# Scores in the values' tile shape, values placed in seven transfers, ScalarE copying two query tiles' scores

## The chip, the cores and the metric

One core of a Trainium2 chip. The metric is the device time in microseconds of one execution, the median of several runs.

## The reference

One transformer block on x of 4 batches x 1024 tokens x 128 channels, all float32. A layer norm with a modulation, attention with 16 heads of 64 dimensions and a relative bias, then a second norm and a gated feed-forward in which weights and activations are quantised in blocks of 16.

```python
rel = jnp.arange(t)[None, :] - jnp.arange(t)[:, None] + (t - 1)
bias = rel_bias[rel]                      # 255 rows: an index past the end takes the last
scores = jnp.einsum('bhid,bhjd->bhij', q, k) * scale + bias
attn = jax.nn.softmax(scores, axis=-1)
out = jnp.einsum('bhij,bhjd->bhid', attn, v)
x = x + ga * (out.transpose(0, 2, 1, 3).reshape(b, t, h * dh) @ w_out.T)
```

With 1024 tokens and 255 bias rows, every key of the query tiles 0 to 5 (128 queries each) takes the same last bias, which softmax does not see; only tiles 6 and 7 have keys with another bias.

## The kernel before, in words

After a preparation of some 40 us, attention runs over 32 units (8 pairs of heads x 4 batches), then comes the feed-forward. The heads of a pair are called a = 0 and 1. A unit has 16 steps, one a query tile of 128 queries by 1024 keys: steps 0 to 7 are head 0, steps 8 to 15 head 1. Each engine has its own queue, written out by hand step by step (`slot(u, s)` in each engine's function); the units 1 to 28 are a loop. TensorE's queue works on even steps only: it scores tiles s and s + 1 and then takes the pieces and values that the tables `PIECES` and `PV_STEPS` give for that step.

- *Scores* (L841, TensorE): a tile is two halves of 512 keys, each one matmul on 64 rows and all 128 columns of the array; the two halves lie on different rows and run side by side. The weights are the queries (`q_set`), the moving data the keys (`k_set`), which are laid out so by DMA. A float32 matmul shows as two instructions. The results go to one of two slots of PSUM, `s_ps`, by the step's parity.
- *Add and minimum* (L729, VectorE): adds the bias strip to the slot, negates, writes `scores` (a ring of four in SBUF) and the row's minimum `low`. Only then may the slot be scored again.
- *Exponential* (L696, ScalarE) in place, with the row sum. *Transpose* (L739, VectorE) of 32x32 blocks into `p_turned`, two steps after the add.
- *Values* (L859, TensorE): once a head has its 8 tiles, its run of 32 key blocks is multiplied by `v_set`, on 32-row by 64-column parts of the array, eight of them (four row quarters, two sides), in three blocks of 5, 13 and 18 to 32, at steps 2, 4, 6 (head 1 of the unit before) and 10, 12, 14 (head 0). Results lie in the lower halves of the four banks of `o_ps`. ScalarE then copies them to `o_t` (L701).
- *Pieces*: v (L809), q and k of the next unit (L826) and y, the output projection (L819), two to four at a step, written to the upper halves of the banks of `o_ps` (two regions), evicted by ScalarE to `v_stage`, `stage` and `y_out` (L676, L668, L681). GpSimd scales y and adds it to x (L604, L607).
- *Placing* (SyncE, one DMA queue in order, L530 to L568): for each unit the hidden state is copied to `h_unit`; then for each head two transfers of queries (64 rows x 4 KB) and two of keys (64 rows x 2 KB), which wait that the unit before has scored that head; then 16 transfers a head of 32 rows x 2 KB into `v_set`, which wait that the values run before has ended (`pv_done`).
- In the last units the second norm of earlier batches (`LN2_...` steps) is added to VectorE's, ScalarE's and GpSimd's queues; the last batch's follows attention.

Of the kernel before, what the change touches and what calls it, by code (L numbers as in the profile page):

```python
# [48 lines left out]
EXP_LAG = 1  # L49
# [4 lines left out]
RUN_COLS = QT * QUAD  # L54


PV_STEPS = {2: (1, 0, 5), 4: (1, 5, 18), 6: (1, 18, 32), 10: (0, 0, 5), 12: (0, 5, 18), 14: (0, 18, 32)}

PIECES = ((0, "v", 0, 0), (0, "v", 1, 0), (0, "q", 0, 1), (2, "y", 0, -1), (2, "y", 1, -1),
          (8, "q", 1, 1), (8, "k", 0, 1), (8, "k", 1, 1), (10, "y", 2, -1), (10, "y", 3, -1))  # L60
FIRST_PIECES = (("q", 0), ("q", 1), ("k", 0), ("k", 1))

EVICT_STEP = {("v", 0): 0, ("v", 1): 1, ("q", 0): 1, ("y", 0): 2, ("y", 1): 2, ("q", 1): 8, ("k", 0): 9, ("k", 1): 9,
              ("y", 2): 10, ("y", 3): 10}
O_STEP = {7: 1, 15: 0}
INVERT_STEP = {2: 1, 10: 0}
DRAIN = 12
# [25 lines left out]
def exists(u, what, offset):  # L93

    if what == "y":
        return not (isinstance(u, int) and u + offset < 0)
    return not (isinstance(u, int) and u + offset >= UNITS)


def pieces_of(u):  # L100

    listed = [p for p in PIECES if exists(u, p[1], p[3])]
    if isinstance(u, int) and u == UNITS - 1:
        listed += [(STEPS + t, what, i, 0) for t, what, i, offset in PIECES if what == "y"]
    return listed


def pieces_before(u):

    if isinstance(u, int) and u == 0:  # L110
        return len(FIRST_PIECES)
    return len(FIRST_PIECES) + len(pieces_of(0)) + len(PIECES) * (u - 1)


def region_of(u, place):

    start = pieces_before(u) if isinstance(u, int) else pieces_before(1)
    return (start + place) % 2


def pieces_at(u, s):

    return [(place, what, i, u + offset) for place, (t, what, i, offset) in enumerate(pieces_of(u)) if t == s]


def pieces_until(u, what, i):

    return 1 + [p[1:3] for p in pieces_of(u)].index((what, i))


def evictions_at(u, s):

    listed = []
    for place, (t, what, i, offset) in enumerate(pieces_of(u)):
        late = EVICT_STEP[what, i] + (STEPS if t >= STEPS else 0)
        if late == s:
            listed.append((place, what, i, u + offset))
    return listed
# [22 lines left out]

def run_at(u, s, steps):

    t = s % STEPS
    if t not in steps:
        return None
# [4 lines left out]
    if s >= STEPS and run == 0:  # L171
        return None
    return run, 2 * (u if run == 0 or s >= STEPS else u - 1) + run

# [295 lines left out]
def attention(nc, wqkv_t, wout_t, corners, sb, ln2, clamp):  # L470
    with ExitStack() as ctx:
# [10 lines left out]
        wout_gated = sbuf("wout_gated", [P, 2 * 2 * D])  # L482
# [10 lines left out]
        q_set = [sbuf(f"q_set{a}", [P, T]) for a in range(2)]  # L493
        k_set = [sbuf(f"k_set{a}", [P, HALF]) for a in range(2)]
        v_set = [sbuf(f"v_set{a}", [P, QUADS, QT, DH]) for a in range(2)]

        s_ps = ctx.enter_context(nc.psum_tensor("s_ps", [P, 2, T], F32))
        o_ps = ctx.enter_context(nc.psum_tensor("o_ps", [P, QUADS, 512], F32))
        regions = [o_ps[:, 2 * r:2 * r + 2, RUN_COLS:2 * RUN_COLS] for r in range(2)]
# [14 lines left out]
        v_placed = [sem(f"v_placed{a}") for a in range(2)]  # L514
        scored = sem("scored")
# [12 lines left out]
        with nc.Block() as block:  # L528

            @block.sync  # L530
            def _(sync):
# [13 lines left out]
                def place_v(n, a):  # L545
# [3 lines left out]
                    if not (isinstance(n, int) and n == 0):  # L549
                        sync.wait_ge(pv_done, 2 * n - 1 + a)  # L550
# [828 lines left out]
```

## Time and profile before

| | us |
|---|---|
| median of 3 runs | 1562.62 (1562.42 to 1562.63) |
| profiled execution | 1561.68 |
| its span, first to last instruction | 1559.9 |
| TensorE busy | 1455.5 |
| VectorE busy | 1392.4 |
| ScalarE busy | 933.4 |
| GpSimd busy | 516.7 |
| one unit in the middle | 41.59 |

The span runs from the first to the last instruction of the core; the execution's own time holds 1.8 us more. The mean granted clock of TensorE was 0.969 of full speed, and full through the middle of attention. Attention lasts from about 50 to 1400 us; from 98.5 to 1262.6 us the transposes of one unit begin 41.59 us after those of the unit before, so this stretch is read from one unit. Busy times say how full an engine is; which engine sets the pace is read from the waits and from the starts in order of time.

### The profile page before, as it was taken

Reading aid. Unit: us, or ns where it says so; the run is one execution under the profiler, and the core shown is the slowest. Engines: PE = TensorE matmul, PEld = TensorE weight load, DVE = VectorE, ACT = ScalarE, POOL = GpSimd, SP = SyncE. Lnnn points to the kernel's source line nnn. Section 1 sums busy time; section 2 is a strip of 40 time slices with the busy share of each in tenths; the row PEclk is TensorE's granted clock in tenths of the full one; section 3 lists DMA queues with packets and bytes.
Section 4 is the critical chain, followed back from the end, with each engine's and each line's share of the span. In section 5 each row is a group of like instructions: output and inputs, shape, how many; then the busy total and the mean of one; then the engine's idle time right before and its main releaser. Section 6 shows DMA issues by size and latency. Waiting matters only on the chain. (4 is left out here: it accounts for less than half of the span.)

```text
span 1559.9 us, 52409 instructions
## 1 busy us (share of the span) xinstructions
PE 1455.5 (93%) x20997; PEld 897.5 (58%) x20997; DVE 1392.4 (89%) x1971; ACT 933.4 (60%) x1555; POOL 516.7 (33%) x490
## 2 busy tenths in 40 slices
PE   6799999999999999999999999999999999874677
PEld 3356656566666565665665656666656565552565
DVE  7599999999999999999999999999999999997996
ACT  4466666666666666666666666666666666652342
POOL 4312232223222322123222322232223322456865
PEclk8799999999999999999999999999999999997897
DMA  6444444444444443444444444444444444410000
GB/s 191 110 102 102 109 118 105 100 106 111 104 108 103 104 104 92 94 109 107 101 104 113 116 101 100 106 114 108 100 98 106 100 96 93 99 29 1 7 20 28
DMA packets 90237, 148.95 MB, mean 95 GB/s; under 512 B 22208, under 2 KB 35712, under 8 KB 90192
## 3 DMA queue, kind: packets, MB, share of 16 engines
q1 hardware_dynamic: 88208, 143.43, 39.0%
q0 software_dynamic: 1840, 4.52, 0.9%
q8 instruction: 28, 0.46, 0.1%
q10 hardware_dynamic: 144, 0.39, 0.1%
q14 instruction: 17, 0.14, 0.0%
HBM read 9.85 MB, written 4.19 MB: 9 GB/s over the span
## 5 line engine op out<-in xcount | busy, mean ns | idle before, releaser
L696 ACT ACTIVATE scores<-scores,low 128x1024 f32<-128x1024 f32 x512 | 587.5, 1148 | 301.0 <-DVE low L729 301.0
L729 DVE CUSTOM_DVE_ANT_0 scores<-s_ps,strip 128x1024 f32<-128x1024 f32 x512 | 619.1, 1209 | 131.3 <-PE s_ps L841 118.0
L739 DVE STREAM_TRANSPOSE p_turned<-scores 128x1024 f32<-128x1024 f32 x512 | 634.9, 1240 | 0.0
L841 PE MATMUL s_ps<-k_set,q_set 64*128 64x512 f32 x2048 | 534.3, 629 | 14.2 <-DVE low L729 7.4
L859 PE MATMUL o_ps<-p_turned,v_set 32*64 32x256 f32 x16384 | 517.6, 380 | 11.5 <-ACT y_out L681 11.5
L859 PEld LDWEIGHTS o_ps<-p_turned,v_set 32*64 32x64 f32 x16384 | 372.0, 132 | 214.1 <-issue 110.8
L604 POOL TENSOR_TENSOR y_out<-y_out,row_inv 128x512 f32<-128x512 f32 x128 | 133.1, 1040 | 725.9 <-ACT y_out L681 725.9
L841 PEld LDWEIGHTS s_ps<-k_set,q_set 64*128 64x128 f32 x2048 | 172.6, 188 | 216.2 <-issue 130.9
L607 POOL TENSOR_TENSOR x_sb<-x_sb,y_out 128x512 f32<-128x512 f32 x128 | 164.5, 1285 | 10.1
L819 PEld LDWEIGHTS o_ps<-wout_gated,o_t 128*128 128x128 f32 x1024 | 119.1, 191 | 50.2 <-issue 47.2
L826 PE MATMUL o_ps<-hT,w_pair 128*128 (+1 forms) x512 | 130.0, 397 | 7.6 <-issue 6.0
L819 PE MATMUL o_ps<-wout_gated,o_t 128*128 (+1 forms) x1024 | 131.2, 281 | 2.4 <-issue 2.4
L701 ACT ACTIVATE o_t<-o_ps 128x1024 f32<-128x1024 f32 x64 | 65.6, 1024 | 98.7 <-PE o_ps L859 98.7
L826 PEld LDWEIGHTS o_ps<-hT,w_pair 128*128 128x128 f32 x512 | 89.3, 189 | 52.4 <-issue 35.3
L681 ACT ACTIVATE y_out<-o_ps 128x512 f32<-128x512 f32 x128 | 76.0, 597 | 35.7 <-PE o_ps L819 35.3
L696 ACT ACTIVATION_READ_ACCUMULATOR scores<-scores,low 128x1 f32 x512 | 97.0, 189 | 0.0
L668 ACT ACTIVATE stage<-o_ps 128x512 f32<-128x512 f32 x128 | 72.7, 594 | 27.2 <-PE o_ps L826 26.6
L809 PEld LDWEIGHTS o_ps<-w_pair,h_unit 128*128 128x128 f32 x512 | 60.4, 194 | 25.0 <-issue 22.7
L809 PE MATMUL o_ps<-w_pair,h_unit 128*128 128x128 f32 x512 | 66.5, 284 | 0.0
L676 ACT ACTIVATE v_stage<-o_ps 128x512 f32<-128x512 f32 x64 | 37.9, 592 | 40.0 <-PE o_ps L809 40.0
L1297 PE MATMUL hid_ps<-ident,hid_q 128*128 128x128 f32 (+1 forms) x96 | 17.6, 333 | 30.0 <-DVE hid_q L1244 12.1
L729 DVE DVE_READ_ACCUMULATOR2_ANT low<- 128x1 f32 x512 | 42.5, 83 | 0.0
(115 smaller groups left out, 715.5 us busy)
## 6 DMA issues: line engine op xcount, KB each, us to landing
v_set<-v_stage SPq DMA_DIRECT2D x1024, 64.0 KB, 2.0
q_set<-stage SPq DMA_DIRECT2D x128, 256.0 KB, 3.7
h_unit<-hT SPq DMA_DIRECT2D x32, 512.0 KB, 3.3
k_set<-stage SPq DMA_DIRECT2D x128, 128.0 KB, 3.7
x_sb<-x_in SPq DMA_DIRECT2D x4, 512.0 KB, 6.9
corner_up<-bias_t SPq DMA_DIRECT2D x1, 2048.0 KB, 10.1
corners<-corner SPq DMA_DIRECT2D x1, 2048.0 KB, 7.5
strip<-corners POOLq DMA_DIRECT2D x16, 128.0 KB, 2.9
```

The lines of the kernel that those rows point to most:

```text
L604: nc.gpsimd.tensor_tensor(y, y, inverse, ALU.mult).then_inc(y_order, 1)
L607: nc.gpsimd.tensor_tensor(tiles, tiles, y, ALU.add).then_inc(added, 1)
L668: nc.scalar.activation(stage[:, 0 if what == "q" else 1, i * HALF:(i + 1) * HALF].rearrange("p (r c) -> p r c", r=2), region, ACT.Copy, sc ...
L681: nc.scalar.activation(y_out[:, i % 2, :].rearrange("p (r c) -> p r c", r=2), region, ACT.Copy).then_inc(y_copied, 1)
L696: nc.scalar.activation(scores[:, r, :], scores[:, r, :], ACT.Exp, scale=-1.0, bias=low[:, r:r + 1], accum_out=row_sum[:, i:i + 1]).then_in ...
L729: nc.vector.tensor_tensor_reduce(out=scores[:, r, :], in0=s_ps[:, s % 2, :], in1=strip[a][:, first:first + T], scale=-1.0, scalar=BIG, op0 ...
L739: nc.vector.transpose(p_turned[:, run, i % QT, :], scores[:, i % SCORE_RING, :]).then_inc(turned, 1)
L809: last = nc.tensor.matmul(out, h_unit[:, kt * P:(kt + 1) * P], w_pair[:, 2, :].rearrange("p (a d) -> p a d", a=2), start=True, stop=True)
L819: last = nc.tensor.matmul(region[:, k // 2, (k % 2) * D:(k % 2 + 1) * D], o_t[:, t, :], wout_gated[:, bass.ds(ring, D)], start=True, stop= ...
L826: last = nc.tensor.matmul(region[:, r, :], w_pair[:, ("q", "k").index(what), :], hT[:, bass.ds((n % B) * T + i * HALF + r * RUN_COLS, RUN_ ...
L841: last = nc.tensor.matmul(s_ps[:, t % 2, h * HALF:(h + 1) * HALF], q_set[a][rows, qt * P:(qt + 1) * P], k_set[a][rows, :], start=True, sto ...
L859: last = nc.tensor.matmul(o_ps[DH * side:DH * side + DH, quad, 0:RUN_COLS], v_set[a][rows, block_of_tile, kt, :], p_turned[rows, a, :, key ...
```

## The change

- The scores of two query tiles are computed together on the values' 32-row by 64-column parts of the array: tile s on the row quarters 0 and 1 (one for each half of the keys), tile s + 1 on the quarters 2 and 3, queries 0 to 63 and 64 to 127 on the two column sides. The 64 dimensions are summed in two steps of 32 (`dims`). 16 float32 matmuls a pair in place of 4. The four last ones of a tile each count `scored[slot]` up.
- `q_set` and `k_set` are laid out for it: 8 transfers of queries (32 rows, four runs of 512 bytes each) and 8 of keys (32 rows x 2 KB) for each head, 32 a unit in place of 8. Queries may go before the keys are staged.
- `v_set` is one tile for both heads; for each of four rotations by 32 rows it holds a copy of `v_stage`, rows and heads together. Seven transfers of 128, 96, 32, 64, 64, 32 and 96 rows x 4 KB in place of 32. They wait until both values runs of the unit before have ended.
- Pieces take whole banks of `o_ps` (512 columns), no longer beside a values run. Values runs go in two blocks of 7 and 9 pairs of key blocks, at steps 4, 6 and 12, 14; the last run in one, at step 18. Queries of the next unit move from step 0 to step 8, its second key piece to step 10. Each matmul that ends one of the eight parts of a run counts `pv_done` up.
- VectorE takes two tiles, then transposes two tiles in one instruction. ScalarE works in double steps: `o_t`, copy, exponential, evictions, exponential.
- Query tiles 3 and 5 of each head (`COPIED`): ScalarE copies the scores from PSUM to `scores` without the bias, and VectorE takes the negated maximum from there with a reduction. The exponential has scale 1 for them.
- `wout_gated` is single; GpSimd gates it after the unit's last residual. The second norm's steps move by one.

```diff
-EXP_LAG = 1
+SLOTS = 2
...
+COPIED = (3,5,)
+
+PV_STEPS = {4: (1, 0, 7), 6: (1, 7, 16), 12: (0, 0, 7), 14: (0, 7, 16)}
+
+PIECES = ((0, "v", 0, 0, 0), (0, "v", 1, 1, 0), (2, "y", 0, 2, -1), (2, "y", 1, 3, -1),
+          (8, "q", 0, 0, 1), (8, "q", 1, 1, 1), (8, "k", 0, 2, 1),
+          (10, "k", 1, 0, 1), (10, "y", 2, 1, -1), (10, "y", 3, 3, -1))
...
 def place_qk(n, a):
+    for what in range(2):
+        for side in range(2):
+            if a == 0:
+                count = 4 * n + (2 if what == 0 else 3 + side)
+                if what == 1 or side == 0:
+                    sync.wait_ge(qk_staged, count)
...
+            for quad in (range(2 * side, 2 * side + 2) if what == 0 else range(side, QUADS, 2)):
+                for dims in range(2):
+                    rows = slice(DH * a + QUAD * dims, DH * a + QUAD * dims + QUAD)
+                    own = slice(QUAD * quad, QUAD * quad + QUAD)
...
 def place_v(n):
+    sync.wait_ge(v_staged, 2 * n + 2)
...
+        sync.wait_ge(pv_done, 8 * 2 * n)
+    for turn in range(QUADS):
+        edge = QUAD * turn
+        sync.dma_start(v_set[edge:P, turn, :, :, :],
+                       v_stage[0:P - edge, :, :, :]).then_inc(v_placed, 16)
+        if turn > 0:
+            sync.dma_start(v_set[0:edge, turn, :, :, :],
+                           v_stage[P - edge:P, :, :, :]).then_inc(v_placed, 16)
...
+def double(u, s):
+    run = output_at(u, s)
+    if run is not None:
+        act.wait_ge(pv_done, 8 * run + 8)
...
+    if s < STEPS and copied_by_act(u, s + 1):
+        g = STEPS * u + s + 1
+        r = (s + 1) % SCORE_RING
+        act.wait_ge(scored[(s + 1) % SLOTS], 4 * (QT * u + s // 2) + 4)
+        if live(u, s + 1 - SCORE_RING):
+            act.wait_ge(turned, g - SCORE_RING + 1)
+        nc.scalar.activation(scores[:, r, :], s_ps[:, (s + 1) % SLOTS, :], ACT.Copy).then_inc(copied, 1)
+    if s < STEPS:
+        exponential(u, s)
+    for piece in pieces_at(u, s):
+        evict(*piece)
+    if s < STEPS:
+        exponential(u, s + 1)
...
+def smallest(u, s):
+    if copied_by_act(u, s):
+        r = s % SCORE_RING
+        dve.wait_ge(copied, copies(u, s))
+        nc.vector.tensor_reduce(low[:, r:r + 1], scores[:, r, :], axis=AX.X, op=ALU.max,
+                                negate=True).then_inc(largest, 1)
+        return
...
+def turn(u, i):
...
+    dve.wait_ge(exped, STEPS * u + i + 2)
...
+    nc.vector.transpose(p_turned[:, run, i % QT:i % QT + 2, :].rearrange("p s k -> p (s k)"),
+                        scores[:, i % SCORE_RING:i % SCORE_RING + 2, :].rearrange("p s k -> p (s k)")
+                        ).then_inc(turned, 2)
...
+if s % 2 == 0:
+    if s < STEPS:
+        smallest(u, s)
+        smallest(u, s + 1)
+    turn(u, s - T_LAG)
...
+def score(u, s):
+    a = s // QT
+    if s % QT == 0:
+        pe.wait_ge(qk_placed[a], 256 * u + 256)
+    for dims in range(2):
+        for t in (s, s + 1):
+            if dims == 0 and live(u, t - SLOTS):
...
+                if copied_by_act(unit, before):
+                    pe.wait_ge(copied, copies(unit, before))
+                else:
+                    pe.wait_ge(biased, summed(unit, before))
+            for half in range(2):
+                quad = 2 * (t % 2) + half
+                rows = slice(QUAD * quad, QUAD * quad + QUAD)
+                for side in range(2):
+                    at = t % QT // 2 * P + DH * side
+                    last = nc.tensor.matmul(
+                        s_ps[DH * side:DH * side + DH, t % SLOTS, half * HALF:(half + 1) * HALF],
+                        q_set[a][rows, dims, at:at + DH], k_set[a][rows, dims, :],
+                        start=(dims == 0), stop=(dims == 1))
+                    if dims == 1:
+                        last.then_inc(scored[t % SLOTS], 1)
...
 def multiply(u, s, a, n):
+    first, end = (0, KEY_BLOCKS // 2) if s == LAST_PV else PV_STEPS[s][1:]
...
+        evicted(u, s)
+    for i in range(first, end):
+        for side in range(2):
+            block_of_tile, kt = divmod(2 * i + side, QT)
...
+                if i == KEY_BLOCKS // 2 - 1:
+                    last.then_inc(pv_done, 1)
```

## Rows read from the trace of the kernel before

**Rows 1.** The page, part 1: busy time, share of the span, instructions of each engine.

```profile
PE 1455.5 (93%) x20997; PEld 897.5 (58%) x20997; DVE 1392.4 (89%) x1971; ACT 933.4 (60%) x1555; POOL 516.7 (33%) x490
```

**Rows 2.** Stretches: us; busy PE, PEld, DVE, ACT, POOL; clock, DMA share, GB/s.

```profile
60.40:98.50 38.10, 33.91 (x360) 17.45 (x361) 36.91 (x50) 24.68 (x42) 4.31 (x5) 0.91 0.50 115
...
680.80:722.40 41.60, 41.39 (x643) 25.30 (x642) 37.77 (x53) 26.66 (x45) 14.33 (x16) 1.00 0.46 110
...
1304.90:1352.20 47.30, 42.82 (x640) 25.05 (x636) 47.06 (x84) 29.87 (x49) 20.27 (x16) 0.96 0.40 93
1352.20:1400.00 47.80, 36.38 (x632) 22.10 (x640) 46.60 (x85) 26.33 (x43) 25.61 (x20) 0.90 0.17 39
```

**Rows 3.** Waits in that middle unit: total us, times, longest.

```profile
DVE scores L729 <- PE s_ps L841: 4.0, 8, 0.6
...
PEld s_ps L841 <- DVE low L729: 1.9, 5, 0.4
...
PEld o_ps L859 <- ACT y_out L681: 1.5, 2, 0.8
```

**Rows 4.** TensorE in order of time, one unit: start us, us, then the instructions.

```profile
673.06 1.99 PE L841 MATMUL s_ps<-k_set,q_set 64*128 64x512 f32 x8
...
678.29 1.13 PE L841 MATMUL s_ps<-k_set,q_set 64*128 64x512 f32 x4
679.35 2.05 PE L819 MATMUL o_ps<-wout_gated,o_t 128*128 x16
681.34 1.13 PE L841 MATMUL s_ps<-k_set,q_set 64*128 64x512 f32 x4
682.39 1.52 PE L859 MATMUL o_ps<-p_turned,v_set 32*64 32x256 f32 x40
683.85 1.99 PE L841 MATMUL s_ps<-k_set,q_set 64*128 64x512 f32 x8
685.77 3.25 PE L859 MATMUL o_ps<-p_turned,v_set 32*64 32x256 f32 x104
688.95 1.99 PE L841 MATMUL s_ps<-k_set,q_set 64*128 64x512 f32 x8
690.87 3.28 PE L859 MATMUL o_ps<-p_turned,v_set 32*64 32x256 f32 x112
694.07 1.99 PE L841 MATMUL s_ps<-k_set,q_set 64*128 64x512 f32 x8
...
714.65 1.99 PE L841 MATMUL s_ps<-k_set,q_set 64*128 64x512 f32 x8
```

**Rows 5.** VectorE in order of time, same unit.

```profile
705.75 1.22 DVE L729 CUSTOM_DVE_ANT_0 scores<-s_ps,strip 128x1024 f32<-128x1024 f32 x1
...
706.90 1.24 DVE L739 STREAM_TRANSPOSE p_turned<-scores 128x1024 f32<-128x1024 f32 x1
708.07 1.19 DVE L729 CUSTOM_DVE_ANT_0 scores<-s_ps,strip 128x1024 f32<-128x1024 f32 x1
```

**Rows 6.** Groups of instructions by line: count, busy us, mean ns, idle before.

```profile
L701 ACT ACTIVATE o_t<-o_ps 128x1024 f32<-128x1024 f32 x64 | 65.6, 1024 | 98.7 <-PE o_ps L859 98.7
...
L1251 DVE TENSOR_REDUCE hid_scale<-hid 128x44 f32<-128x704 f32 (+1 forms) x16 | 14.0, 876 | 0.1
...
L979 DVE TENSOR_REDUCE scale<-hT 128x32 f32<-128x512 f32 x8 | 5.1, 660 | 4.9 <-POOL hT L968 4.9
```

**Rows 7.** DMA issues of the page (KB, us to landing), then SyncE's queue in time.

```profile
v_set<-v_stage SPq DMA_DIRECT2D x1024, 64.0 KB, 2.0
...
h_unit<-hT SPq DMA_DIRECT2D x32, 512.0 KB, 3.3
...
678.68 25.57 SPq L553 DMA_DIRECT2D v_set<-v_stage  x32
...
705.66 1.16 SPq L539 DMA_DIRECT2D q_set<-stage  x2
706.88 2.39 SPq L542 DMA_DIRECT2D k_set<-stage  x2
```

More of the change, by code:

```diff
@@ L111, in pieces_before, with written @@
         return len(FIRST_PIECES)
[L112 to L138, printed above, removed]
+    none_yet = sum(1 for p in PIECES if p[4] < 0)
+    return len(FIRST_PIECES) - none_yet + len(PIECES) * u
+def written(u, what, i):
+    return pieces_before(u) + 1 + [p[1:3] for p in PIECES if p[4] >= 0 or u > 0].index((what, i))
 def units(engine, slot, drain):
@@ L170, in run_at, with copied_by_act, copies, summed @@
         return None
-    if s >= STEPS and run == 0:
+    if s >= STEPS and run == 0 or s >= LAST_PV and steps is PV_STEPS:
         return None
     return run, 2 * (u if run == 0 or s >= STEPS else u - 1) + run
+def copied_by_act(u, s):
+    return s % QT in COPIED
+def copies(u, s):
+    return 2 * len(COPIED) * u + sum(1 for t in range(s + 1) if copied_by_act(u, t))
+def summed(u, s):
+    return (STEPS - 2 * len(COPIED)) * u + sum(1 for t in range(s + 1) if not copied_by_act(u, t))
 def ln2_batch(u, s, when):
@@ L513, in attention @@
         qk_placed = [sem(f"qk_placed{a}") for a in range(2)]
-        v_placed = [sem(f"v_placed{a}") for a in range(2)]
-        scored = sem("scored")
+        v_placed = sem("v_placed")
+        scored = [sem(f"scored{slot}") for slot in range(SLOTS)]
         biased = sem("biased")
+        copied = sem("copied")
+        largest = sem("largest")
         exped = sem("exped")
@@ L780, in _, with write @@
             def _(pe):
[L781 to L801 removed]
+                def write(what, i, bank, n):
                     if what == "v":
@@ L853, in multiply @@
-                    for j in range(first, end):
-                        block_of_tile, kt = divmod(j, QT)
-                        key = kt * P + block_of_tile * QUAD
-                        side = j % 2
-                        for quad in range(QUADS):
-                            rows = slice(QUAD * quad, QUAD * quad + QUAD)
-                            last = nc.tensor.matmul(
-                                o_ps[DH * side:DH * side + DH, quad, 0:RUN_COLS],
-                                v_set[a][rows, block_of_tile, kt, :],
-                                p_turned[rows, a, :, key:key + QUAD],
-                                start=(j < 2), stop=(j >= KEY_BLOCKS - 2))
```

313 lines of the change are left out of this document (140 added, 173 removed).

## The prediction

> **What bounds the kernel now.** I read the page first. TensorE is busy 93% of the span and VectorE 89% [rows 1], so either may be the bound. The stretches decide it [rows 2]: in a middle unit of 41.60 us TensorE is busy 41.39 and VectorE 37.77, ScalarE 26.66. In the last two stretches, where the second norm's work lies in VectorE's queue, VectorE is busy 47.06 of 47.30 and 46.60 of 47.80. The waits of the middle unit [rows 3] agree: VectorE waits 4.0 us for scores, a weight load of TensorE 1.9 us for VectorE and 1.5 us for an eviction, and those loads mostly lie under running matmuls. So the units up to 1262 us, of equal length, go at TensorE's pace, and the last ones at VectorE's.
>
> TensorE's order of work shows what its 41.59 us are [rows 4] (the same block starts at 673.06 and 714.65). A lone query tile of scores takes 1.05 us from start to start (678.29, 681.34), a pair 1.92 (683.85, 688.95). The slope is 0.87 a tile: two passes of 0.43 with two matmuls side by side. What is left is 0.18. A values block of 40, 104 or 112 matmuls takes 1.46, 3.18 and 3.20. Eight matmuls run side by side, and a block with an odd number of key blocks ends with two half-filled passes: 6, 14 and 14 passes, 0.215 each, again with 0.17 left. So each change from one shape of matmul to another costs 0.17 to 0.19. The waste is at the changes, not in the streams.
>
> A sentence beside it: the Trainium skill (TensorEngine Tiling (Array Packing), Key Properties) says that changing the tiling mode drains TensorE while changing the tile does not; by that, the trace agrees at 0.18 us a change, and the sum below would be the same from the rows alone.
>
> **The change, part by part.**
>
> *TensorE.* Scores go from 64x128 to the values' 32x64 shape: 32 matmuls a pair in place of 8, eight at a time instead of two, each with half the rows, so four passes of 512 columns either way. No row shows such a score. From below it is 4 x 0.43 = 1.72 us a pair (the values' passes at eight at a time cost 0.215 for 256 columns, the same rate); from above the present 1.92, with the switch still paid. I take 1.72 plus a switch only where the neighbour has another shape. Changes of shape per half unit now: scores-pieces-scores-y-scores-values-scores-values-scores-values-scores, 10. After: scores-pieces-scores-pieces-scores, 4, as scores and values are one shape. Saved: 12 x 0.18 = 2.2 us a unit. Values blocks become 7 and 9 whole pairs (14 and 18 passes, 32 a run) instead of 34: 2 runs x 2 x 0.215 = 0.86 us. Queries and keys as 512 columns instead of 2 x 256 are the same passes. Together 3.1 us: TensorE alone 41.6 - 3.1 = 38.5 us.
>
> *VectorE.* The add-and-minimum takes 1.15 us start to start, a transpose 1.16 [rows 5]. Transposes are joined by twos. Two reductions give 0.88 us for 704 elements and 0.66 for 512 [rows 6], a fixed part near 0.08, so I take 2 x 1.16 - 0.08 = 2.24 for the joined one. A maximum of 1024 elements by those rows is 1.24 long and, with the overlap of its neighbours, about 1.16: replacing four adds saves nothing. Beside 16 x 2.31 the 37.77 us of [rows 2] hold at most 0.8 of small work; I keep 0.3 on the path. Sum: 12 x 1.15 + 4 x 1.16 + 8 x 2.24 + 0.3 = 36.7 us, still below TensorE.
>
> *ScalarE.* Four copies a unit, 128x1024 out of PSUM, at 1.02 each [rows 6]: 26.7 + 4.1 = 30.8 of some 39 us; covered. What they give is early release: the slot of tile 3 or 5 is free 1.1 us after its scores, not 2.3. If ScalarE is late, TensorE and VectorE's maximum wait for it.
>
> *The coupling.* Both slots of a pair must be read before the next pair is scored, and VectorE's joined transpose (2.24) lies behind them. A VectorE slot is 2.30 + 2.24 = 4.54. With A the end of a pair's scores, TensorE then has pieces (v or y 1.8, from the 1.99 of a y block less a change [rows 4]; a query or key piece two passes, 0.86; so q q k 2.6, k y y 2.7) or values (14 x 0.215 = 3.0, 18 x 0.215 = 3.9), then 1.72 of scores, and 0.18 at each change. First half: the v pieces end at A+2.0, but the second slot is read at A+2.4 and the next scores end at A+4.4; from there the copies let TensorE run ahead: y and scores end at 8.3, values 11.3, scores 13.1, values 17.0, scores 18.8, with 0.1 for gaps 18.9. VectorE needs 4 x 4.54 + 0.15 = 18.3. Second half, TensorE unbroken: 2.6 + 1.7 + 2.7 + 1.7 + 3.0 + 1.7 + 3.9 + 1.7 + 4 x 0.18 = 19.7, and 0.4 for gaps at its waits: 20.1. ScalarE has three evictions in each of two slots and its copy of tile 13 comes near 11.3; VectorE then waits some 0.9 us, but is through the last pair at 17 when TensorE asks at 18.4. **Unit 39.0 us.**
>
> *SyncE's queue.* Behind the end of the previous values run (its wait moves: v_set is one tile for both heads) stand 7 value transfers, the unit's hidden-state copy, 16 transfers of queries and keys for head 0; the next unit's first scores wait for the last one. Today 32 value issues last 25.57 us with one wait inside, 0.63 us each without it [rows 7] (and 64 KB lands 2.0 us after its issue). The two new 32-partition kinds are priced so, though keys today take 2.39 us for two, behind 512 KB of queries. 7 x 0.63 + 1.2 + 0.8 + 16 x 0.63 + 0.4, the last landing 1.4 us after its 0.63: 18.3 us. Head-room: 2 MB of values at the 213 GB/s of [rows 7] (768 KB from 705.66 to 709.27) is 9.8 us, at the rate between a landing of 64 KB in 2.0 and 512 KB in 3.3 (344 GB/s) 6.1 us. That can hold the issues back by up to 1.5 us or so: 18.3 to 19.8. TensorE gives it 1.7 + 18.4 = 20.1 us. Hidden, with 0.3 to 1.8 to spare. The values themselves are wanted 11.3 us after that wait ends (scores 1.7, then 9.6 to the values) and land after 7.5 to 11. Head 1's 16 transfers start after the last scores and are wanted a half unit later; hidden.
>
> *Ends.* At the start the first scores wait for 16 transfers, 16 x 0.63 + 1.4 = 11.5 us, instead of 4, some 3.6 of issue and 2 of landing [rows 7]; the queries may leave 1 to 2 us before the keys are staged: +4. The first unit, 38.1 us now, is mostly VectorE's: -1. The stretches at VectorE's pace save 0.6 us each from joined transposes, less new waits: -2. GpSimd's gating moves behind the last residual, with half a unit to spare: nothing.
>
> **Sum.** 28 unit periods x (41.6 - 39.0) = -73; +4 -1 -2: -72. The profiled execution took 1561.7 us around its span of 1559.9; the median of the runs is 1562.6. 1562.6 - 72 = **1490 us**.
>
> **The rivals.** (1) *The transfer queue becomes the bound, slower than before.* For: keys are issued at up to 1.2 us today. Against: these stand behind larger transfers. At 1.2 us for 16, the chain is 18.3 + 9.1 = 27.4, 7.3 over its cover: 29 x 7.3 = 212 us on top, 1702. It decides where the loss passes 2.5 us a unit, a mean issue of 0.63 + (2.5 + 1.8)/16 = 0.90. Chance 0.08; that it takes back 0.5 to 2 us a unit (1505 to 1548) 0.12. (2) *Scores in eight tiles run slower than 0.43 a pass*, say 1.92 a pair: 8 x 0.2 x 29 = +46, 1536. Against: the values blocks hold the rate. 0.10. (3) *Handshakes*: VectorE and TensorE wait in turn, each half near 19.8: unit 40.2, 29 x 1.2 = +35, 1525. For: 4.0 us of VectorE's waits today would grow. 0.10. (4) *Everything hides*: TensorE alone, 38.2 to 38.5 a unit, 1467 to 1476. 0.12. (5) *Completion signals*: eight matmuls of each pair, and eight of each run, now count a semaphore up, where one did. If TensorE were held for them as for one more change of shape, 0.18 us [rows 4], at 8 pairs and 2 runs, it costs 1.8 a unit, 29 x 1.8 = +52, 1542; 0.04. The Trainium skill (TensorE: Matmul & The Clock Gate, The cost: per-tile semaphore tail) says increments serialise at about 26 ns each, an estimate of 0.18 us for seven more; no row here shows it. (6) *The change does not do what it says*, the array still treating scores and values as two shapes: 8 changes a unit stay, 8 x 0.18 = 1.4, +42, 1532, counted with (2); all of the gain eaten by some wait, no change: 0.02.
>
> **How the numbers follow.** The forecast has 0.42, with a range of its own of 1478 to 1507. The range from 1466 takes in (4), to 1545 most of (1), (2), (3) and (5). Leaving out rival 1's slower end, the 0.2% (3 us) that a measurement can tell from no change holds 0.02. Slower: 0.09. Faster: 0.89.
>
> **What would show it.** Right: a period near 39; scores starting 1.72 apart from values blocks, values blocks of 112 and 144 matmuls at 3.0 and 3.9; the switch of 0.18 only beside pieces; VectorE waiting for scores 2 us a unit. Wrong: a wait of the first scores for DMA k_set or q_set, issues over 0.7 us; TensorE waiting for ScalarE's copies; score pairs over 1.8 us. The prediction fails if a unit's chain through SyncE exceeds 20.1 us.

## The result and the profile after

The changed kernel takes 1517.49 us (median of 4 runs, 1513.77 to 1519.38), the kernel before 1562.52 beside it (1560.77 to 1562.63): 0.9711 of the time, interval 0.9691 to 0.9732. It is faster by 45 us where 72 were forecast; the time lies in the range of 1466 to 1545.

The page of the changed kernel, part 1 and groups of part 5 and 6; they answer to [rows 1], [rows 6] and the transfers of [rows 7]:

```profile
PE 1386.5 (91%) x26885; PEld 921.5 (61%) x26885; DVE 1360.3 (90%) x1587; ACT 1029.6 (68%) x1683; POOL 517.3 (34%) x490
...
L787 DVE STREAM_TRANSPOSE p_turned<-scores 128x2048 f32<-128x2048 f32 x256 | 589.8, 2304 | 0.0
...
L762 DVE TENSOR_REDUCE low<-scores 128x1 f32<-128x1024 f32 x128 | 155.8, 1217 | 1.5 <-ACT scores L743 1.4
...
L743 ACT ACTIVATE scores<-s_ps 128x1024 f32<-128x1024 f32 x128 | 131.3, 1025 | 4.7 <-DVE p_turned L787 2.6
...
k_set<-stage SPq DMA_DIRECT2D x512, 64.0 KB, 2.0
```

TensorE lost 69 us of busy time and VectorE 32, and both are still about 90% full. So the share of busy time again doesn't say who sets the pace.

Stretches of the changed kernel, columns as in [rows 2]; the first two units, then one in the middle:

```profile
64.00:106.10 42.10, 36.55 (x555) 18.89 (x547) 36.85 (x39) 27.10 (x44) 0.00 (x0) 0.88 0.47 113
106.10:149.10 43.00, 40.20 (x832) 26.62 (x824) 36.84 (x39) 29.60 (x49) 10.03 (x10) 0.96 0.47 114
665.50:705.30 39.80, 39.14 (x832) 26.10 (x824) 36.97 (x40) 29.66 (x49) 13.26 (x14) 1.00 0.51 127
```

The middle unit takes 39.8 us where [rows 2] had 41.6. TensorE is idle for 0.66 of them now, where it was idle for 0.21. By the starts of each unit's first transpose, the 42.3 us between the spans (1559.9 and 1517.6) divide so:

| place | before | after | measured | forecast |
|---|---|---|---|---|
| first transpose begins | 60.4 | 64.0 | +3.6 | +4 |
| first period | 38.1 | 42.1 | +4.0 | -1 |
| second period | 41.6 | 43.1 | +1.5 | -2.6 |
| the next 27 periods | 1122.5 | 1072.5 | -50.0 | -70 |
| the last two periods and the rest | 297.3 | 296.0 | -1.3 | -2 |

So 20 of the missing us lie in 27 equal units (39.72 instead of 39.0), and 9 in the first two.

TensorE in the middle unit, changed kernel, in order of time, to be read against [rows 4]:

```profile
671.58 4.13 PE L914 MATMUL o_ps<-p_turned,v 32*64 32x256 f32 x144
675.47 1.97 PE L895 MATMUL s_ps<-k_set,q_set 32*64 32x512 f32 x32
677.93 2.84 PE L859 MATMUL o_ps<-hT,w_pair 128*128 x6 [0.50 <-ACT o_t L733]
680.70 1.97 PE L895 MATMUL s_ps<-k_set,q_set 32*64 32x512 f32 x32
...
687.21 3.27 PE L914 MATMUL o_ps<-p_turned,v 32*64 32x256 f32 x112
690.23 1.97 PE L895 MATMUL s_ps<-k_set,q_set 32*64 32x512 f32 x32
691.95 4.13 PE L914 MATMUL o_ps<-p_turned,v 32*64 32x256 f32 x144
695.87 2.06 PE L895 MATMUL s_ps<-k_set,q_set 32*64 32x512 f32 x32
...
706.54 3.28 PE L914 MATMUL o_ps<-p_turned,v 32*64 32x256 f32 x112 [0.16 <-ACT y_out L702]
...
715.21 1.97 PE L895 MATMUL s_ps<-k_set,q_set 32*64 32x512 f32 x32
```

Scores to values is 1.72 us (690.23 to 691.95), the values blocks take 3.02 and 3.92 (687.21 to 690.23, 691.95 to 695.87): the streams cost what they were forecast to. The pair of scores behind the v pieces is not in these lines: it lasts from 699.85 to 702.42, 2.57 us to the next start where another pair before pieces takes 1.90 (720.44 to 722.34), since VectorE has not yet read the second slot. The profile counts that as busy time. What is new are the waits for ScalarE, 0.50 and 0.16 us. The first half lasts from 695.87 to 715.21, 19.34 us for a forecast 18.9, the second from 675.47 to 695.87, 20.40 for 20.1.

VectorE in that first half, changed kernel, to be read against [rows 5]:

```profile
700.40 2.31 DVE L787 STREAM_TRANSPOSE p_turned<-scores 128x2048 f32<-128x2048 f32 x1
703.00 1.23 DVE L774 CUSTOM_DVE_ANT_0 scores<-s_ps,strip 128x1024 f32<-128x1024 f32 x1 [0.29 <-DVE p_turned L787]
...
705.29 2.30 DVE L787 STREAM_TRANSPOSE p_turned<-scores 128x2048 f32<-128x2048 f32 x1
707.51 0.16 DVE L803 RECIPROCAL row_inv<-row_sum 128x8 f32<-128x8 f32 x1
707.89 1.22 DVE L774 CUSTOM_DVE_ANT_0 scores<-s_ps,strip 128x1024 f32<-128x1024 f32 x1 [0.21 <-issue]
...
712.77 1.23 DVE L774 CUSTOM_DVE_ANT_0 scores<-s_ps,strip 128x1024 f32<-128x1024 f32 x1 [0.30 <-DVE p_turned L787]
```

The adds that open a slot begin at 703.00, 707.89, 712.77 (and 698.11): a slot is 4.89 us, not 4.54. VectorE waits for itself. Without a wait the joined transpose is followed after 2.22 us (705.29 to 707.51), as priced; the add that comes next begins 2.60 after it (700.40 to 703.00). That add writes one of the four places of `scores`, and with two tiles in each step it is a place that the joined transpose is just reading. The joined transposes themselves never stood waiting (idle time before them 0.0 in the page's line L787), so it is not that they wait for two exponentials at once. The waits of the whole run, VectorE's and TensorE's, give it 35.8 us:

```profile
DVE scores L774 <- PE s_ps L895: 67.0, 62, 21.6
DVE scores L774 <- DVE p_turned L787: 35.8, 124, 0.3
```

```profile
PE s_ps L895 <- DMA k_set<-stage: 15.2, 3, 11.0
PE o_ps L859 <- ACT o_t L733: 14.2, 29, 0.5
...
PE o_ps L914 <- ACT y_out L702: 6.3, 32, 0.8
```

29 waits of 0.5 us: every unit has the 0.50 of the timeline. VectorE is later at the end of the first half, so are the exponential and `o_t` behind it, and the query pieces need `o_t` out of their banks.

SyncE's queue, changed kernel, in the middle and in the second unit, to be read against [rows 7]:

```profile
675.95 1.16 SPq L575 DMA_DIRECT2D v<-v_stage  x2
...
682.42 0.52 SPq L584 DMA_DIRECT2D h_unit<-hT  x1
683.32 5.37 SPq L561 DMA_DIRECT2D q_set<-stage  x8
688.89 5.07 SPq L564 DMA_DIRECT2D k_set<-stage  x8
```

```profile
123.81 6.33 SPq L561 DMA_DIRECT2D q_set<-stage  x8
130.34 6.82 SPq L564 DMA_DIRECT2D k_set<-stage  x8
```

In the middle the last key issue ends at 693.96. Its landing is an estimate: 2.0 us from issue to landing by the page's line for `k_set`, less the 0.6 of the issue itself, so 1.4 later, 695.4. The first scores start at 695.87. Some 0.5 us to spare, the low end of the 0.3 to 1.8. In the second unit the same 16 issues take 13.3 us instead of 10.6, and the first scores do wait for them:

```profile
138.74 3.19 PE L895 MATMUL s_ps<-k_set,q_set 32*64 32x512 f32 x32 [2.13 <-DMA k_set<-stage]
```

This pair also takes 3.19 us instead of 1.97: after the wait the granted clock is 0.51 of full speed from 139.5 to 143.0.

### The profile page after: what moved, and what is told of

Its sections match the earlier page's. It is cut to its first block and busy times, and to the rows that moved or that the text cites. A ratio compares the mean times of both kernels' runs of the same rounds, so it can differ in the third digit from the quotient of the medians.

```text
span 1517.6 us, 64442 instructions
## 1 busy us (share of the span) xinstructions
PE 1386.5 (91%) x26885; PEld 921.5 (61%) x26885; DVE 1360.3 (90%) x1587; ACT 1029.6 (68%) x1683; POOL 517.3 (34%) x490
## 5 line engine op out<-in xcount | busy, mean ns | idle before, releaser
L787 DVE STREAM_TRANSPOSE p_turned<-scores 128x2048 f32<-128x2048 f32 x256 | 589.8, 2304 | 0.0
L774 DVE CUSTOM_DVE_ANT_0 scores<-s_ps,strip 128x1024 f32<-128x1024 f32 x384 | 460.0, 1223 | 116.8 <-PE s_ps L895 67.0
L895 PE MATMUL s_ps<-k_set,q_set 32*64 32x512 f32 x8192 | 537.8, 602 | 27.2 <-DMA k_set<-stage 15.2
L914 PE MATMUL o_ps<-p_turned,v 32*64 32x256 f32 x16384 | 477.0, 376 | 6.3 <-ACT y_out L702 6.3
L914 PEld LDWEIGHTS o_ps<-p_turned,v 32*64 32x64 f32 x16384 | 419.7, 132 | 96.1 <-issue 52.9
L895 PEld LDWEIGHTS s_ps<-k_set,q_set 32*64 32x64 f32 x8192 | 192.7, 132 | 214.0 <-issue 137.6
L762 DVE TENSOR_REDUCE low<-scores 128x1 f32<-128x1024 f32 x128 | 155.8, 1217 | 1.5 <-ACT scores L743 1.4
L854 PE MATMUL o_ps<-wout_gated,o_t 128*128 128x128 f32 x1024 | 129.9, 281 | 6.0 <-ACT o_t L733 6.0
L743 ACT ACTIVATE scores<-s_ps 128x1024 f32<-128x1024 f32 x128 | 131.3, 1025 | 4.7 <-DVE p_turned L787 2.6
L859 PEld LDWEIGHTS o_ps<-hT,w_pair 128*128 128x128 f32 x256 | 44.2, 192 | 101.2 <-issue 74.9
```

Source lines behind the costliest of these rows:

```text
L743: nc.scalar.activation(scores[:, r, :], s_ps[:, (s + 1) % SLOTS, :], ACT.Copy).then_inc(copied, 1)
L762: nc.vector.tensor_reduce(low[:, r:r + 1], scores[:, r, :], axis=AX.X, op=ALU.max, negate=True).then_inc(largest, 1)
L774: nc.vector.tensor_tensor_reduce(out=scores[:, r, :], in0=s_ps[:, s % SLOTS, :], in1=strip[a][:, first:first + T], scale=-1.0, scalar=BIG, ...
L787: nc.vector.transpose(p_turned[:, run, i % QT:i % QT + 2, :].rearrange("p s k -> p (s k)"), scores[:, i % SCORE_RING:i % SCORE_RING + 2, : ...
L854: last = nc.tensor.matmul(o_ps[:, bank, k * D:(k + 1) * D], o_t[:, (i % 2) * GROUP + k, :], wout_gated[:, a * D:(a + 1) * D], start=True, ...
L859: last = nc.tensor.matmul(o_ps[:, bank, :], w_pair[:, ("q", "k").index(what), :], hT[:, bass.ds((n % B) * T + i * HALF, HALF)], start=True ...
```

## The experiments

Each was timed in 4 runs beside the kernel before; ratios are to that kernel. A period is the time from one unit's first transpose to the next one's in the middle. Of each edit the main lines are shown; counts in other engines' waits that follow from it change with it.

**two_turns.** The changed kernel with the joined transpose as two again.

```diff
-nc.vector.transpose(p_turned[:, run, i % QT:i % QT + 2, :].rearrange("p s k -> p (s k)"),
-                    scores[:, i % SCORE_RING:i % SCORE_RING + 2, :].rearrange("p s k -> p (s k)")
-                    ).then_inc(turned, 2)
+for t in (i, i + 1):
+    nc.vector.transpose(p_turned[:, run, t % QT, :], scores[:, t % SCORE_RING, :]).then_inc(turned, 1)
```

> The changed kernel with its joined transpose of two tiles issued as two transposes of one tile each, as the kernel before had them. Theory A (ring wait): in the changed kernel VectorE's next add writes the ring place that the joined transpose in front of it has just read, so it waits for that transpose to drain, 0.29 us in each of 8 slots (slot 4.89 us where I had 4.54). With two instructions the add writes the place of the first one, done 1.2 us earlier, and the wait goes: slot 1.15 + 1.15 + 2 x 1.16 = 4.62, VectorE 37.3 us a unit, TensorE the bound again: period 38.7 to 39.1 instead of 39.71, and 1517 falls by 17 to 28 us to about 1495. Theory B (the wait is a fixed price of an add behind a transpose, or TensorE bounds the unit anyway): period 39.7 and no change, or slower by the 0.08 a slot that joining saves.

1502.81 us (1498.04 to 1504.46), ratio 0.9615 [0.9593, 0.9638]: 15 us less than the changed kernel with one more instruction a pair of tiles, a little less than the 17 to 28 of theory A. The period is 39.25 in the mean. The wait for `p_turned` and the one for `o_t` are gone. TensorE now waits for something else, 19 times instead of 3 (its timeline, then its waits of the whole run):

```profile
722.62 2.06 PE L895 MATMUL s_ps<-k_set,q_set 32*64 32x512 f32 x32 [0.41 <-DMA k_set<-stage]
```

```profile
PE s_ps L895 <- DMA k_set<-stage: 20.3, 19, 11.0
```

Periods spread from 38.94 to 39.64 where they had been within 0.14 of each other: the next chain, SyncE's, lay right behind.

**even_blocks.** The kernel before, with values blocks of whole pairs of key blocks.

```diff
-PV_STEPS = {2: (1, 0, 5), 4: (1, 5, 18), 6: (1, 18, 32), 10: (0, 0, 5), 12: (0, 5, 18), 14: (0, 18, 32)}
+PV_STEPS = {2: (1, 0, 6), 4: (1, 6, 18), 6: (1, 18, 32), 10: (0, 0, 6), 12: (0, 6, 18), 14: (0, 18, 32)}
```

> The kernel before with its values blocks cut after 6 and 18 key blocks instead of 5 and 18, nothing else. Theory A (half-filled passes): two odd blocks a run each end with two half-filled passes; without them a run is 32 passes instead of 34: 2 runs x 2 x 0.215 = 0.86 us a unit, period 41.59 to 40.73, the whole 1562.5 to about 1537. Theory B (a block's odd last key block overlaps with what follows, TensorE loses nothing): period 41.5 to 41.6, within 3 us of 1562.

1539.2 us (1538.05 to 1541.07), ratio 0.9859 [0.9843, 0.9876]. The period is 40.83 in every unit, 0.76 below 41.59, for a term of 0.86. That is 22 us of the run in one constant. The blocks in TensorE's timeline:

```profile
710.45 1.55 PE L859 MATMUL o_ps<-p_turned,v_set 32*64 32x256 f32 x48
711.93 1.99 PE L841 MATMUL s_ps<-k_set,q_set 64*128 64x512 f32 x8
713.85 2.85 PE L859 MATMUL o_ps<-p_turned,v_set 32*64 32x256 f32 x96
716.62 1.99 PE L841 MATMUL s_ps<-k_set,q_set 64*128 64x512 f32 x8
```

Forty-eight matmuls take 1.48 us, as long as 40 did in [rows 4], and 96 take 2.77 where 104 took 3.18: half-filled passes cost a whole one.

**wide_scores.** The changed kernel with scores on 32 rows and all 128 columns: 8 float32 matmuls a pair, and another shape than the values; two signals a tile.

```diff
-for side in range(2):
-    at = t % QT // 2 * P + DH * side
-    last = nc.tensor.matmul(
-        s_ps[DH * side:DH * side + DH, t % SLOTS, half * HALF:(half + 1) * HALF],
-        q_set[a][rows, dims, at:at + DH], k_set[a][rows, dims, :],
-        start=(dims == 0), stop=(dims == 1))
+at = t % QT // 2 * P
+last = nc.tensor.matmul(
+    s_ps[:, t % SLOTS, half * HALF:(half + 1) * HALF],
+    q_set[a][rows, dims, at:at + P], k_set[a][rows, dims, :],
+    start=(dims == 0), stop=(dims == 1))
```

> The changed kernel with its scores as 32 rows by 128 columns (four at a time) instead of 32 by 64 (eight at a time): 8 float32 matmuls a pair, the same four passes of 512 columns, but a shape that differs from the values'. Theory A (changes of shape cost 0.18 us): 8 changes a unit come back, +1.44 us on TensorE; where VectorE bounds (first half) a part is hidden: period 40.5 to 41.15, 1517 to 1540 to 1558. Theory B (the gain came from eight small matmuls filling and draining together, or from the new order, not from the shape being shared): period unchanged at 39.7.

1536.78 us (1535.9 to 1537.75), ratio 0.9838 [0.9822, 0.9854]. The period rises to 40.46, by 0.74 only. In the timeline each of the four borders of a half costs 0.15 to 0.21 (scores to values 1.93, values 3.21 and 4.07), but the 0.5 and 0.16 of waits for ScalarE vanish: part of the price falls into time in which TensorE stood still. That is the same finding from the other side: TensorE wasn't alone in setting the pace.

**no_copies.** The changed kernel without ScalarE's copies.

```diff
-COPIED = (3,5,)
+COPIED = ()
```

> The changed kernel with no query tile copied by ScalarE: tiles 3 and 5 of each head go through VectorE's add and minimum as the others do. Theory A (early release pays): TensorE may not score the next pair until VectorE has read both slots, so after the y pieces it waits 0.3 to 0.5 us in two slots of the first half and the copies' gain of TensorE's lead is lost: period 40.0 to 40.6. Theory B (VectorE's own chain of 4.89 a slot sets the first half, and ScalarE, freed of 4.1 us, evicts o_t 0.5 us earlier): period 39.2 to 39.7, no loss or a gain up to 15 us.

1533.49 us (1529.67 to 1535.69), ratio 0.9816 [0.9794, 0.9839]; periods of 39.96 to 40.52, some 0.5 above the changed kernel's. The early release of a slot is worth about half a microsecond a unit. The 39.72 of the changed kernel already holds that gain.

**h_first.** two_turns, and SyncE copies the next unit's hidden state before it waits for the end of the values run, not behind the value transfers.

```diff
 def place_v(n, more):
     sync.wait_ge(v_staged, 2 * n + 2)
+    if more:
+        copy_h(n + 1)
...
-    sync.dma_start(h_unit[:, :], hT[:, bass.ds((n % B) * T, T)]).then_inc(h_copied, 16)
```

> The two-transposes kernel with SyncE's copy of the next unit's hidden state issued ahead of the wait for the values run, instead of between the value transfers and the queries: 1.2 us less between that wait and the last key transfer. Theory A (with VectorE's wait gone, the chain through SyncE is the bound: the trace of the two-transposes kernel has 0.4 us waits of the first scores for key transfers and periods that scatter from 38.94 to 39.64): periods even out at 38.6 to 38.9, 1503 falls by 8 to 16 us. Theory B (the scatter has another source, TensorE is the bound at 39): periods as before, 1500 to 1503.

1487.03 us (1484.65 to 1490.12), ratio 0.9524 [0.9502, 0.9546]. It beats both kernels, and by 16 us two_turns. The window of a middle unit:

```profile
697.10:735.90 38.80, 38.80 (x833) 26.21 (x828) 37.04 (x47) 29.61 (x49) 11.11 (x12) 1.00 0.51 125
```

In the profile TensorE is busy for all of 38.80 us, and nearly every unit lasts 38.79 or 38.80. One wait for VectorE is hidden in that busy time, at the pair behind the v pieces:

```profile
720.88 2.64 PE L899 MATMUL s_ps<-k_set,q_set 32*64 32x512 f32 x32
723.45 2.05 PE L858 MATMUL o_ps<-wout_gated,o_t 128*128 128x128 f32 x16
```

It takes 2.57 us to the next start, where such a pair takes 1.89 when it doesn't wait (697.11 to 699.00): 0.68 us a unit. The second period fell from 40.69 to 39.82. One issue moved out of the chain took away both the wait of 0.41 and the spread.

**h_first_wide.** h_first with the wider scores of wide_scores; here no idle time hides their price.

```diff
-    at = t % QT // 2 * P + DH * side
-        q_set[a][rows, dims, at:at + DH], k_set[a][rows, dims, :],
+at = t % QT // 2 * P
+    q_set[a][rows, dims, at:at + P], k_set[a][rows, dims, :],
```

> The h_first kernel with scores as 32 rows by 128 columns. On the changed kernel this shape cost 0.75 us a unit where I had 1.44, though each change in the trace took its 0.19. Theory A (there half of it lay under VectorE's waits): with VectorE and SyncE out of the way the whole 8 x 0.18 to 0.19 shows: period longer than h_first's by 1.3 to 1.5 us. Theory B (a shared shape is worth only half): longer by 0.75.

1528.55 us (1524.47 to 1528.9), ratio 0.9778 [0.9757, 0.9799]. The period is 40.29, 1.49 more: 8 borders of shapes a unit, 0.186 us each. This is the term of 0.18 by itself, at its full price. In its timeline:

```profile
690.85 2.00 PE L898 MATMUL s_ps<-k_set,q_set 32*128 32x512 f32 x16
692.78 3.28 PE L917 MATMUL o_ps<-p_turned,v 32*64 32x256 f32 x112
695.99 2.00 PE L898 MATMUL s_ps<-k_set,q_set 32*128 32x512 f32 x16
697.92 4.14 PE L917 MATMUL o_ps<-p_turned,v 32*64 32x256 f32 x144
```

**v14_two.** two_turns with the seven value transfers split by head into 14 of half the size: the same bytes, seven issues more in the chain.

```diff
-sync.dma_start(v_set[edge:P, turn, :, :, :], v_stage[0:P - edge, :, :, :]).then_inc(v_placed, 16)
+for a in range(2):
+    sync.dma_start(v_set[edge:P, turn, a, :, :], v_stage[0:P - edge, a, :, :]).then_inc(v_placed, 16)
```

> The two-transposes kernel with each of the seven value transfers split by head into two: the same bytes, 14 issues instead of 7. Theory A (the chain wait for the values run, value issues, queries, keys, first scores is the bound, at 0.63 us an issue): 7 x 0.63 = 4.4 us on the chain, less what issues were already held back by the transfers' own pace (7 transfers took 6.1 us, 0.87 each), so at least 14 x 0.63 - 6.1 = 2.8: period 39.2 to between 41.9 and 43.6, 1503 to between 1585 and 1640. Theory B (the placing is hidden): period 39.2.

1600.04 us (1593.9 to 1601.61), ratio 1.0231 [1.0204, 1.0258]: slower than the kernel before. Periods alternate between 42.0 and 43.0, in the mean 3.2 over two_turns. In SyncE's timeline value issues of half the size come 0.64 us apart, 14 of them from 711.06 to 719.90, 8.8 us, where seven of full size took 5.6 in two_turns (702.64 to 708.19): 3.2 to 3.3 us more, which is the loss. TensorE waits for keys in nearly every unit, 31 times. Rival 1 is real as a mechanism. Seven issues decide it.

**h_first_c13.** h_first with COPIED = (1, 3) for (3, 5): the slots of other query tiles are released early.

```diff
-COPIED = (3,5,)
+COPIED = (1,3,)
```

> The h_first kernel with ScalarE copying query tiles 1 and 3 of each head instead of 3 and 5. Theory A (TensorE waits for VectorE only after the v pieces, 0.6 to 0.8 us, and a copy of tile 1 gives that slot back 1.1 us earlier): period 0.4 to 0.7 shorter than h_first's. Theory B (the first half is bounded by VectorE's four slots, or tile 5's release is missed as much): same or up to 0.4 longer.

1500.54 us (1498.17 to 1503.9), ratio 0.9611 [0.9588, 0.9634]; the period is 39.33, 0.53 more, which is worse than either theory had it and as much as no copies at all had cost. Which tiles are copied matters: the gain comes with tile 5, whose pair stands between y and the values, and a copy at tile 1 doesn't make up for it (h_first_c135 below adds tile 5 to these two and is back at 38.83).

**h_first_joined.** h_first with the joined transpose back, so that the changed kernel differs from it in the hidden state's place alone.

```diff
-for t in (i, i + 1):
-    nc.vector.transpose(p_turned[:, run, t % QT, :], scores[:, t % SCORE_RING, :]).then_inc(turned, 1)
+nc.vector.transpose(p_turned[:, run, i % QT:i % QT + 2, :].rearrange("p s k -> p (s k)"),
+                    scores[:, i % SCORE_RING:i % SCORE_RING + 2, :].rearrange("p s k -> p (s k)")
+                    ).then_inc(turned, 2)
```

> The h_first kernel with the joined transpose put back: the changed kernel with only SyncE's hidden-state copy ahead of its wait. Theory A (two bounds, one behind the other: first VectorE's 0.29 us wait for its own joined transpose, then SyncE's chain): relieving SyncE alone gives nothing in the steady units, period 39.6 to 39.75, only the wait of 2.1 us in the second unit may go: 1512 to 1517. Theory B (SyncE's chain was the bound of the changed kernel too): period near 38.8.

1515.05 us (1511.25 to 1518.29), ratio 0.9696 [0.967, 0.9723]; period 39.70, second period 41.24 instead of 43.1. So SyncE's chain was not what set the changed kernel's middle units, VectorE's wait was; SyncE's took 1.8 us in the second unit: the wait for keys is 1.27 us there instead of 2.13, and the pair behind it takes 2.07 at full clock instead of 3.19. In the equal units after it took nothing.

**signals8.** h_first with every score matmul counting its slot up, 8 a tile in place of 4.

```diff
-if dims == 1:
+if True:
     last.then_inc(scored[t % SLOTS], 1)
```

> The h_first kernel in which all 32-row by 64-column score matmuls count their slot's semaphore up (8 a tile and 16 a pair instead of 4 and 8), with the waits for 8. Theory A (signals cost TensorE nothing and come in its shadow): period 38.8, as h_first, within 0.1. Theory B (each signal holds the array, 0.02 to 0.03 us each as rival 5 of the prediction has it): 8 x 8 x 0.02 to 0.03 = 1.3 to 1.9 us a unit longer, 1525 to 1545.

1486.81 us (1486.19 to 1489.87), ratio 0.9523 [0.9502, 0.9543], the same period as h_first. Scores start 1.89 us before the pieces in both, and the add begins 2.19 after the scores in both (697.11 and 699.30; here 697.55 and 699.74). Eight signals more in each pair cost nothing that shows. The eight that were added belong to the first of the two `dims` steps, whose results no engine waits for; the last step ends with eight signals in both kernels. What those cost together is not shown by this run. h_first_wide halves them, and there the add begins 2.21 us after the scores.

**warm.** h_first with 8 extra matmuls of 128x128x512 in the first unit, at steps 2, 4 and 6, where there are no values yet; they write a bank that nothing reads.

```diff
+elif isinstance(u, int) and u == 0 and s in (2, 4, 6):
+    for k in range(2 if s == 2 else 3):
+        nc.tensor.matmul(o_ps[:, 3, :], w_pair[:, 0, :], hT[:, 0:HALF], start=True, stop=True)
```

> The h_first kernel with 8 more matmuls (128x128, 512 columns) in the first unit alone, at steps 2, 4 and 6, where that unit has no y pieces or values and TensorE waits 1.3 to 2.6 us at a time for VectorE; their result is read by nobody. Theory A (the first units are long because TensorE, idle in between, is granted half its clock at 68 to 82 us: a pair of scores at 3.1 and 4.7 us starts, three pieces 3.5): more work keeps it at full rate, first period 39.6 to 37 to 38, 1487 down by 1.5 to 3. Theory B (the first unit is long for VectorE and the transfers): first period 39.6 or longer by what the matmuls take, up to 2 us.

1487.24 us (1486.94 to 1488.13), ratio 0.9522 [0.9504, 0.9539]. The first period's window, of h_first and then of warm:

```profile
64.00:103.50 39.50, 34.53 (x560) 18.26 (x549) 36.85 (x46) 27.37 (x44) 0.00 (x0) 0.87 0.47 118
```

```profile
64.00:103.50 39.50, 38.24 (x589) 20.51 (x596) 38.12 (x47) 28.25 (x46) 0.00 (x0) 1.00 0.48 121
```

The granted clock stays full where it had been 0.87, the pairs of scores take 1.97 us again, and the first period is 38.28 instead of 39.58. But the end does not move: TensorE now comes to the first scores of the second unit before their keys,

```profile
93.85 2.21 PE L899 MATMUL s_ps<-k_set,q_set 32*64 32x512 f32 x32 [0.77 <-DMA k_set<-stage]
```

and the second period is 40.60 instead of 39.82. Of the 1.3 us, 0.8 go at once.

**h_first_c135.** h_first with COPIED = (1, 3, 5).

```diff
-COPIED = (3,5,)
+COPIED = (1,3,5,)
```

> The h_first kernel with query tiles 1, 3 and 5 of each head copied by ScalarE, two copies a unit more. Theory A (TensorE's 0.6 us wait after the v pieces goes, and ScalarE, 29.7 of 38.8 us busy, carries 2.05 us more): period 38.2 to 38.5, 1487 to 1470 to 1478. Theory B (ScalarE, in order, comes late with its copies and evictions, VectorE and TensorE wait for it): period 38.8 to 39.5.

1489.15 us (1485.67 to 1490.42), ratio 0.9526 [0.9504, 0.9548]; period 38.83. TensorE, first half, from its second pair of scores on:

```profile
724.43 1.97 PE L899 MATMUL s_ps<-k_set,q_set 32*64 32x512 f32 x32
...
728.53 2.05 PE L899 MATMUL s_ps<-k_set,q_set 32*64 32x512 f32 x32
730.77 3.28 PE L918 MATMUL o_ps<-p_turned,v 32*64 32x256 f32 x112 [0.19 <-ACT y_out L706]
```

The third copy does take away the wait behind the v pieces, 2.57 becomes 1.91 (724.43 to 726.34). But the values start 10.31 us after the half's first scores (720.46), in h_first 10.32 (716.91 and 727.23). They need the bank that `y_out` is evicted from, and ScalarE, whose queue is in order, comes to that eviction at 729.66, behind the copy of tile 3 and an exponential. That is theory B: TensorE waits for ScalarE now instead of VectorE.

## Why the prediction was right or wrong

**TensorE, right in its prices.** A border of shapes at 0.17 to 0.19: h_first_wide measured 0.186. Half-filled passes at 0.86 a unit: even_blocks measured 0.76. Scores at 1.72 a pair: measured so. TensorE alone 38.5: h_first has 38.8 with 0.68 us of waiting in it, so TensorE alone is an estimated 38.1 by these rows, just under the 38.2 to 38.5 of rival 4. The wait behind the v pieces was in the coupling: v pieces to end at A+2.0 and the next scores at A+4.4; h_first has 2.0 and 4.55.

**VectorE, the step that failed.** The slot was put at 2.30 + 2.24 = 4.54; it is 4.89. The joined transpose itself has the forecast price (2.22). What was not counted is a wait that joining makes. In the kernel before, an add and a transpose lie between a transpose and the add that overwrites what it read; in two_turns one transpose does; joined, nothing does, since two places come free at one moment and the next add wants the first of them: 0.38 us from pitch to pitch. The prediction took this part as a saving only, and did not ask who writes next into the ring. Four slots became 19.55 us, longer than the 18.9 that the first half was to last. The loss is then passed on: the exponential, `o_t`, and TensorE before the query pieces by 0.50. By h_first_joined and h_first, the same kernel with and without it, it costs 39.70 - 38.80 = 0.9 us a unit and 28 us in the whole. Those 28 us are only to be had once SyncE's queue is out of the way. In the changed kernel as it was predicted, mending it alone (two_turns) gives 15 of the 27 us that were missing, and SyncE's chain holds the rest back.

**The copies, right in kind.** They let TensorE run ahead: 0.5 us a unit without them or with tile 1 for tile 5.

**SyncE's queue, right for the changed kernel's middle, but too thin for the forecast unit.** The chain was forecast at 18.3 to 19.8 and measured at 20.0 from 675.4 to 695.4, against a cover of 20.4. In the second unit it is 22.8 (115.98 to 138.74). That is past the 20.1 at which the prediction says that it fails; in the changed kernel TensorE waits for keys there (2.1 us) and once more in a late unit (2.2 us at 1254), and in no unit between. Two things showed how thin the cover is: two_turns, in which the quicker TensorE runs into the chain already at 39.25, short of the forecast 39.0, and v14_two, in which seven more issues make the kernel slower than before. Queries and keys were issued every 0.63 to 0.67 us in the middle, as priced, and every 0.79 and 0.85 in the second unit, short of the 0.90 at which the rival decides.

**The ends, half right.** The start was +3.6 for +4. The first two periods were taken as gains of 3.6 together and lost 5.5. The timeline of the first unit, changed kernel, shows where:

```profile
67.79 3.67 PE L895 MATMUL s_ps<-k_set,q_set 32*64 32x512 f32 x32 [2.97 <-DVE low L774]
73.10 4.26 PE L895 MATMUL s_ps<-k_set,q_set 32*64 32x512 f32 x32 [1.64 <-DVE low L774]
```

```profile
67.90:71.30 3.40, 3.40 (x32) 0.85 (x32) 3.19 (x2) 2.25 (x4) 0.00 (x0) 0.50 1.03 235
74.70:81.50 6.80, 6.80 (x29) 2.24 (x14) 6.22 (x6) 2.90 (x6) 0.00 (x0) 0.50 0.00 0
```

The unit has no values to multiply, TensorE stands idle for VectorE between pairs, the granted clock falls to 0.5 of full speed (1.2 of 2.4 GHz) in two stretches (67.9 to 71.3 and 74.7 to 81.5 us), and a pair takes 3.67 and 4.26 us instead of 1.97. The kernel before had smaller idle times there and a mean clock of 0.91 against 0.88. warm showed that this is worth 1.3 us of the first period. Joined transposes (h_first_joined 40.85 against h_first 39.58, both at a mean clock of 0.87) are worth another 1.3. But two_turns, which differs from the changed kernel in the transposes alone and starts at the same 64.0, has a first period of 37.93, all of the 4.0 us back:

```profile
64.04:101.97 37.93, 32.95 (x552) 17.58 (x544) 37.02 (x47) 26.89 (x43) 0.00 (x0) 0.96 0.50 122
```

Its clock was 0.96 there. Each of these periods is from one profiled execution, with a clock of its own, so the split of the 4.0 us between clock and transposes stays open, as does why the same issues take 2.7 us longer in the second unit.

**The rivals.** (1), the queue: only its mild form, in the second unit, and behind the first bound once that was mended. (2), slow eight-tile scores: no, 1.72. (3), handshakes, unit 40.2: nearest to what came; the two engines do wait for each other, by way of the ring, at 39.7. (4), everything hides: no. (5), completion signals: not as a price of TensorE, since signals8 has 8 more a pair at the same period and with 2.19 us to the add in both. The Trainium skill (TensorE: Matmul & The Clock Gate, The cost: per-tile semaphore tail) says that increments of every tile's matmul serialise, at about 26 ns each. The signals at the end of a pair were halved only in h_first_wide (2.21 us to the add), and no run here shows such a tail. (6), no change: no.

That 1517 lies in the range is owed to the range's width. It was drawn for rivals (1), (2), (3) and (5), and none of them holds the wait for the ring.

The forecast of 1490 us was that of a kernel in which neither the ring nor SyncE's chain holds TensorE. Such a kernel exists: h_first, at 1487. It isn't the one that was predicted, and that the two times are 3 us apart is in part luck: its 27 equal units took 5 us less than forecast (38.81 each for 39.0), its first two periods 3 us more (79.4 for 76.1).

Whether a ring of eight places for `scores` would bring the same as two separate transposes wasn't tried. It would tell the ring from everything else that joining changes; as it is, the ring rests on the wait that the profile names (`DVE p_turned`), on the code, and on the wait being gone in two_turns.

## What to carry to other kernels

When two instructions are joined, look not only at the saving but at who writes next into what they read: a ring that was deep enough is then one place too short, and an engine waits for itself. After mending one chain, read the waits again at once, since the next one lay 0.5 us behind here (first VectorE's ring, then SyncE's queue). A chain of transfers is priced by the number of issues in it first: one issue moved out of it was worth 16 us, seven put in cost 97. And an engine that works in order pays for each new duty at its next one: a third copy freed TensorE of one wait and gave it another.

## What the runs showed of the hardware

A 32x64 float32 matmul of 512 columns costs 0.43 us a pass with eight side by side, and going over to another shape costs 0.186 us even between 32x128 and 32x64. Eight signals more in a pair of scores, ahead of its last step, cost nothing that shows. VectorE's add that waits for the joined transpose in front of it starts 2.60 us after that one's start, an instruction that doesn't wait 2.22, so the wait costs 0.38 us. SyncE issues a value transfer every 0.8 us and one of half the bytes every 0.64, so that half the bytes save a fifth of the time of an issue. In the first unit, behind idle times of 2.97 and 1.64 us, TensorE was granted half its clock and pairs of 1.97 us took 3.67 and 4.26; with 8 matmuls more in such idle times, whose results nothing reads, the clock stayed full and the first period was shorter by 1.3 us, of which the second gave 0.8 back.
